# Expert tiles with silu in PSUM, a norm moved to ScalarE, a bias by matmul, and a re-spread chain

## What was changed

`silu` writes its result back into the gate's PSUM bank, except for the shared expert's tile (the last of each half), which goes to `hid` as before. `t1` reads PSUM, and is left out for the shared expert; its coefficient, 1.0, is no longer copied. TensorE waits for `t1`, not `silu`, before it reuses a gate bank. The second half's post norm is scaled by ScalarE in four operations, with a bias `nmr8` that VectorE makes. The value bias comes from full products: the layer norm's shift is added to the transposed rows by ScalarE, and a product of ones with the bias over 128 is accumulated in PSUM, in place of VectorE's add, for both halves. The steps of the second half's chain are put after other tiles.

```diff
+        nmr8 = sb("nmr8", [128, QT])
...
-        CW_GROUPS = [(0, 4, ME), (4, 8, ME), (12, 4, ME), (16, 3, MA), (19, 1, MA), (20, 1, D)]
+        CW_GROUPS = [(0, 4, ME), (4, 8, ME), (12, 4, ME), (16, 3, MA), (19, 1, MA)]
...
-        MOE_PE = {3: 12, 4: 13, 11: 22}
-        MOE_ACT = {4: 10, 5: 12, 6: 14, 12: 21}
-        MOE_DVE = {1: (3, 4), 2: (5, 6, 7, 8), 3: (10,), 6: (15,), 7: (16,), 8: (17,), 9: (18,), 10: (19,), 11: (20,), 12: (13,)}
+        MOE_PE = {4: 12, 5: 13, 13: 22}
+        MOE_ACT = {3: 5, 5: 10, 6: 12, 7: 14, 15: 21}
+        MOE_DVE = {1: (4,), 2: (5,), 3: (6, 7, 8), 4: (10,), 7: (15,), 8: (16,), 9: (17,), 10: (18,), 11: (19,), 12: (20,), 17: (13,)}
...
             for c in range(MOE_C):
                 if c == 2:
                     inv_root(8)
-                if c == 3:
+                if c == 4:
                     inv_root(9)
...
                     act.wait_ge(sem("oT"), h + 3)
-                    nc.scalar.mul(opT[:, :], b6[:, :], C["L1_xattn_ln_a_g"]).then_inc(sem("oT_sb"), 1)
+                    nc.scalar.activation(opT[:, :], b6[:, :], ACT.Identity, scale=C["L1_xattn_ln_a_g"],
+                                         bias=C["L1_xattn_ln_a_b"]).then_inc(sem("oT_sb"), 1)
+                elif i == 5:
+                    act.wait_ge(sem("nmr8"), 1)
+                    for q in range(QT):
+                        last = nc.scalar.activation(nrm[:, q, :], b6[:, q * D:(q + 1) * D], ACT.Identity, scale=lnrs[:, 8, q:q + 1],
+                                                    bias=nmr8[:, q:q + 1])
+                    last.then_inc(sem("a_nrm"), 1)
...
             def silu(c):
                 act.wait_ge(sem("gate_m"), c + 1)
-                if c >= 3:
+                to = gate_bank(c)
+                if c % MOE_T == MOE_T - 1:
+
                     act.wait_ge(sem("t2"), c - 2)
-                nc.scalar.activation(hid[:, c % 3, :], gate_bank(c), ACT.Silu, scale=1.0 / PROD).then_inc(sem("silu"), 1)
+                    to = hid[:, c % 3, :]
+                nc.scalar.activation(to, gate_bank(c), ACT.Silu, scale=1.0 / PROD).then_inc(sem("silu"), 1)
...
-            POST_DVE = {1: (0,), 2: (2,), 3: (1, 3, 4), 5: (5, 6), 6: (7, 8), 8: (10,), 11: (13,), 13: (15,), 14: (16,),
+            POST_DVE = {1: (0,), 2: (2,), 3: (4,), 5: (5, 6), 6: (7, 8), 8: (10,), 11: (13,), 13: (15,), 14: (16,),
...
-                    V.tensor_scalar(avg[:, 0, :], ones[:, :], C["L1_xattn_ln_a_b"], None, ALU.mult).then_inc(sem("shift_rows"), 1)
+
+                    V.tensor_scalar(R["L1_xattn_bv"], R["L1_xattn_bv"], 1.0 / D, None, ALU.mult).then_inc(sem("bv_part"), 1)
...
-                elif i == 1:
-                    dve.wait_ge(sem("bias_ps"), 1)
-                    link(V.tensor_tensor(R["L1_xattn_bv"], R["L1_xattn_bv"], b7[:, 0:D], ALU.add))
...
-                elif i == 3:
+                elif i == 4:
                     dve.wait_ge(sem("o1_ps"), h + 1)
-                    link(V.tensor_tensor(scr[:, :, :], rows_of(b6), over(R["L1_xattn_bv"]), ALU.add))
-                elif i == 4:
-                    norm_a(6 + 2 * h, scr)
+                    norm_a(6 + 2 * h, rows_of(b6))
+                elif i == 5 and h == 0:
+                    norm_b(6 + 2 * h, rows_of(b6), nrm)
                 elif i == 5:
-                    norm_b(6 + 2 * h, scr, nrm)
+                    dve.wait_ge(sem("ln_inv"), 9)
+                    V.scalar_tensor_tensor(nmr8[:, :], lnmv[:, 8, :, 0], -1.0, lnrs[:, 8, :], ALU.mult, ALU.mult).then_inc(sem("nmr8"), 1)
                 elif i == 6:
+                    if h:
+                        dve.wait_ge(sem("a_nrm"), 1)
...
-                V.tensor_tensor(hid[:, c % 3, :], hid[:, c % 3, :], cw_tiles(h, t, 1)[:, 0, :], ALU.mult).then_inc(sem("t1"), 1)
+                if t == MOE_T - 1:
+                    return
+                if c >= 3:
+                    dve.wait_ge(sem("t2"), c - 2)
+                V.tensor_tensor(hid[:, c % 3, :], gate_bank(c), cw_tiles(h, t, 1)[:, 0, :], ALU.mult).then_inc(sem("t1"), 1)
...
-            POST_PE = {0: 0, 1: 1, 2: 3, 9: 12, 11: 13, 20: 22}
+            POST_PE = {0: 0, 2: 3, 9: 12, 11: 13, 20: 22}
...
-                elif i == 1 and h == 0:
-                    pe.wait_ge(sem("shift_rows"), 1)
-                    T.matmul(b7[:, 0:D], avg[:, 0, :], wv1[:, :], start=True, stop=True).then_inc(sem("bias_ps"), 1)
                 elif i == 3:
                     pe.wait_ge(sem("oT_sb"), 3 + h)
+                    pe.wait_ge(sem("bv_part"), 1)
                     for q in range(QT):
-                        last = T.matmul(b6[:, q * D:(q + 1) * D], opT[:, q * D:(q + 1) * D], wv1[:, :], start=True, stop=True)
+                        o = b6[:, q * D:(q + 1) * D]
+                        T.matmul(o, ones[:, :], R["L1_xattn_bv"], start=True, stop=False)
+                        last = T.matmul(o, opT[:, q * D:(q + 1) * D], wv1[:, :], start=False, stop=True)
...
-                if c >= 3:
+                if c >= 3 and (c - 3) % MOE_T == MOE_T - 1:
                     pe.wait_ge(sem("silu"), c - 2)
+                elif c >= 3:
+                    pe.wait_ge(sem("t1"), c - 2 - (c - 2) // MOE_T)
```

More of the change, by code:

```diff
@@ L348, in _ @@
                             rows = cw_dram[h, 0:NE, :].rearrange("(t e) q -> e t q", e=2)[e, t0:t0 + n, :]
-                        elif w == MA:
+                        else:
                             rows = cw_dram[h, NE:NE + NA, :].rearrange("(t e) q -> e t q", e=4)[e, t0 - 16:t0 - 16 + n, :]
-                        else:
-                            rows = cw_dram[h, NE + NA:NE + NA + 1, :]
                         sp.dma_start(cw_tiles(h, t0, n)[e * w:(e + 1) * w], rows.unsqueeze(0).broadcast_to([w, n, QH])).then_inc(
@@ L1151, in t1 @@
                         dve.wait_ge(sem(f"cw_in{h}_{k}"), 16 * (D // w))
-                V.tensor_tensor(hid[:, c % 3, :], hid[:, c % 3, :], cw_tiles(h, t, 1)[:, 0, :], ALU.mult).then_inc(sem("t1"), 1)
+                if t == MOE_T - 1:
[3 more added lines that the diff above has]
+                V.tensor_tensor(hid[:, c % 3, :], gate_bank(c), cw_tiles(h, t, 1)[:, 0, :], ALU.mult).then_inc(sem("t1"), 1)
             def t2(c):
-                dve.wait_ge(sem("t1"), c + 1)
+                dve.wait_ge(sem("t1"), c + 1 - (c + 1) // MOE_T)
                 dve.wait_ge(sem("up"), c + 1)
```

## The program it belongs to

```python
x = x + tanh(g_xattn[0]) * L0_xattn(layernorm(x), ctx)
x = x + tanh(g_ffn[0]) * L0_ffn(layernorm(x))
x = x + tanh(g_xattn[1]) * L1_xattn(layernorm(x), ctx, mask)
x = x + tanh(g_ffn[1]) * L1_ffn(layernorm(x))

def L1_xattn(text, audio, mask):          # ends in a layer norm of its own
    t = layernorm(text) * ln_t_g + ln_t_b
    a = layernorm(audio) * ln_a_g + ln_a_b
    q, k, v = t @ Wq + bq, a @ Wk + bk, a @ Wv + bv
    w = softmax(where(mask == 0, -1e9, q @ k.T * scale))
    return layernorm(w @ v) * ln_p_g + ln_p_b

def L1_ffn(x):                            # 32 experts of width 64, 16 anchors of width 32, 1 shared of width 64
    cw = top-6 routing weights of sigmoid(x @ gate_weight.T), in 2 of 4 groups, sum scaled to 0.2
    routed = sum_e cw[:, e] * ((silu(x @ w_gate[e]) * (x @ w_up[e])) @ w_down[e])
    shared = (silu(x @ shared_w_gate) * (x @ shared_w_up)) @ shared_w_down
    anchor = the same form, with the one anchor of the first choice
    return routed + shared + 0.1 * anchor
```

## Where the time went without the edit

| what | value |
|---|---|
| time, median of 3 runs | 525.69 us (525.41 to 526.46) |
| the profiled execution, its own time | 523.44 us |
| its span | 521.6 us |
| PE busy | 466.8 us, 89% |
| DVE busy | 399.7 us, 77% |
| ACT busy | 361.6 us, 69% |
| POOL busy | 212.9 us, 41% |
| attention ends, VectorE takes the row sums (L882) | at 414.04 us |
| the value-bias add of half 1 on VectorE (L1046) | 0.69 us, at 419.62 us |
| the coefficients of half 1 leave for memory (L339) | at 460.60 us |
| the last tile's t1 (L1152), t2 (L1160) | at 514.14 and 514.87 us |

### Profiler output for the unedited kernel

The page is one execution under the profiler, slowest core; times in us unless marked ns, Lnnn a source line. Parts: engine busy times, 40 slices in busy tenths (PEclk is TensorE's granted clock), DMA queues, the critical chain, the costliest instruction groups (busy, mean ns, idle before and its releaser), DMA issues.

```text
span 521.6 us, 10964 instructions
## 1 busy us (share of the span) xinstructions
PE 466.8 (89%) x4281; PEld 300.6 (58%) x4281; DVE 399.7 (77%) x875; ACT 361.6 (69%) x657; POOL 212.9 (41%) x202
## 2 busy tenths in 40 slices
PE   2857799999989999999999999899899879679996
PEld 1313466666666765566676556576577645346664
DVE  3599699988776759966797998688855586997764
ACT  2863389999877765568999567878799835265553
POOL 3944889899621135510102552011000044256554
PEclk9978899999999999999999999999999997999999
DMA  8435412223247000002100000000099000049700
GB/s 296 101 56 91 100 31 42 42 46 58 42 97 148 1 1 1 1 1 72 35 1 1 1 1 2 1 1 1 13 195 220 11 1 2 1 96 204 156 1 21
DMA packets 48452, 28.60 MB, mean 55 GB/s; under 512 B 35757, under 2 KB 41361, under 8 KB 48145
## 3 DMA queue, kind: packets, MB, share of 16 engines
q1 hardware_dynamic: 47536, 24.76, 22.8%
q10 hardware_dynamic: 864, 3.15, 1.7%
HBM read 20.43 MB, written 0.79 MB: 41 GB/s over the span
## 4 chain that ended last, share of the span: by engine, by line
PE 57%; DVE 21%; ACT 6%; POOL 5%; DMA 4%; SPq 3%; issue 3%; POOLq 0%; DVEq 0%; ACTq 0%
PE acc L1338 6%; PE acc L1340 6%; PE acc L1339 6%; PE bk L1269 6%; PE sco L1304 6%; PE sco L1306 6%; PE sco L1305 6%; DVE p_lo L860 5%; DVE mx L864 3%; DMA c_key<-p_lo 3%; POOL h_key L400 2%; ACT p_hi L643 2%; PE sco L1486 2%; PE sco L1487 2%; PE sco L1488 2%
## 5 line engine op out<-in xcount | busy, mean ns | idle before, releaser
L860 DVE TENSOR_TENSOR p_lo<-p_f,p_hi 128x512 f16<-128x512 f32 x141 | 101.2, 732 | 42.9 <-ACT p_f L644 37.5
L864 DVE TENSOR_REDUCE mx<-bk 128x1 f32<-128x512 f32 (+1 forms) x156 | 97.1, 661 | 14.0 <-PE bk L1269 13.7
L445 POOL TENSOR_TENSOR p_lo<-p_f,p_hi 128x512 f16<-128x512 f32 x63 | 76.0, 1210 | 52.3 <-ACT p_f L644 52.2
L481 POOL TENSOR_TENSOR p_lo<-p_f,p_hi 128x512 f16<-128x512 f32 x42 | 48.9, 1165 | 107.2 <-ACT p_hi L703 107.2
L643 ACT ACTIVATE p_hi<-sco 128x512 f16<-128x512 f32 (+1 forms) x102 | 60.8, 596 | 44.0 <-PE sco L1306 32.8
L643 ACT ACTIVATE p_hi<-sco,ck 128x512 f16<-128x512 f32 (+1 forms) x102 | 70.5, 691 | 26.1 <-PE sco L1306 23.7
L1338 PE MATMUL acc<-h_val,p_hi 128*128 128x128 f16 (+1 forms) x408 | 73.6, 219 | 7.6 <-DVE p_lo L860 5.1
L1338 PE MATMUL acc<-c_val,p_hi 128*128 128x129 f16 (+1 forms) x408 | 74.6, 219 | 3.3 <-DVE p_lo L860 1.8
L1339 PE MATMUL acc<-c_val,p_hi 128*128 128x128 f16 (+1 forms) x408 | 74.5, 220 | 0.0
L1340 PE MATMUL acc<-c_val,p_lo 128*128 128x129 f16 (+1 forms) x408 | 74.4, 219 | 0.0
L1339 PE MATMUL acc<-h_val,p_hi 128*128 128x128 f16 (+1 forms) x408 | 73.5, 219 | 0.0
(11 more groups left out here) (292 smaller groups left out, 1169.8 us busy)
## 6 DMA issues: line engine op xcount, KB each, us to landing
ctx_nat<-in_ctx_dram ACTq DMA_DIRECT2D x2, 1024.0 KB, 9.1
ctx_nat<-cw_rows SPq DMA_DIRECT2D x2, 1024.0 KB, 14.1
h_val<-cw_rows SPq DMA_DIRECT2D x2, 1024.0 KB, 14.0
ctx_nat<-cw_rows SPq DMA_DIRECT2D x2, 512.0 KB, 6.4
c_val<-cw_rows SPq DMA_DIRECT2D x2, 512.0 KB, 18.3
h_val<-cw_rows SPq DMA_DIRECT2D x2, 512.0 KB, 6.5
h_key<-cw_rows SPq DMA_DIRECT2D x2, 512.0 KB, 19.4
c_val<-cw_rows SPq DMA_DIRECT2D x4, 192.0 KB, 17.1
```

The source lines that it names most:

```text
L445: nc.gpsimd.tensor_tensor(p_lo[:, c % GRP, :], p_f[:, c % GRP, :], p_hi[:, c % GRP, :], ALU.subtract).then_inc(sem("p_low_pool"), 1)
L481: nc.gpsimd.tensor_tensor(p_lo[:, s, :], p_f[:, s, :], p_hi[:, s, :], ALU.subtract).then_inc(sem("hid_lo"), 1)
L860: V.tensor_tensor(p_lo[0:n, s, :], p_f[0:n, s, :], p_hi[0:n, s, :], ALU.subtract).then_inc(sem("p_low"), 1)
L864: V.reduce_max(mx[:, j, g:g + 1], bank[:, 0:n], axis=AX.X).then_inc(sem("mx"), 1)
```

## Expected

In the expert stage the second half's chain first starves TensorE, later TensorE alone is the bound; 2.7 + 1.5 + 0.4 - 0.9 - 0.5 = 3.2 us less gives 522.5 us, range 520.2 to 524.6 us.

## Measured

The edit hardly moved the run time (-0.45%).

The changed kernel takes 522.24 us (median of 11 runs), beside 523.94 us for the kernel before (median of 11, the three first runs among them). The ratio measured is 0.9955, with a 95% interval of 0.9938 to 0.9973: faster by 0.45%, about 2.4 us. (The quotient of the two medians is 0.9968, 1.7 us, within that interval; what follows goes by the ratios.) The forecast was 522.5 us, 3.2 us less than the 525.69 us of the three first runs.

A forecast was written before the change was run, and what follows sets the result against it.

The forecast's parts named there:

- silu in PSUM: Second half's routing and nearby tiles: products with routing rows read PSUM, the 1.59 us one falls to 0.69 us; about 1.5 us gained.
- The earlier start of routing: Start of the expert stage: routing begins 1.3 us earlier with one tile (1.4 us of VectorE) more done; 2.7 us gained.
- the moved norm: Second half's post norm: 2.05 us leaves VectorE, which finishes tile 3 meanwhile; TensorE's 3.20 us wait at 429.78 us mostly goes.
- the stretch at a granted clock of 0.69: TensorE, after its 3.20 us wait at 429.78 us: this slow-clock stretch should mostly go along with the wait.
- The return of the coefficients: Second half's routing rows: coefficients leave about 1 us later, are wanted some 4 us sooner; a wait costing 0.5 us.
- The strongest way to lose: Tiles 21 and 25: later coefficient transposes and copy delay rows 4 us or more, giving 527 us; held unlikely, slower 0.06.
- The value bias: Extra TensorE pieces: 0.7 us net lost in the attention stage and 0.2 us in the second half's chain.
- The last tile: End of the expert stage: the last tile has no product with routing rows; about 0.4 us gained.

## Review

### Why the prediction was right, and which of its terms were mis-sized

The prediction said 522.5 us, 3.2 us less than before; 522.24 us was measured, a gain of 2.4 us by the ratio 0.9955. The direction and the mechanism held: the second half's chain of norm, logits and routing held VectorE and starved TensorE, and the change shortened it. Two terms were mis-sized, in opposite directions, and the credit among the parts was wrong. Without the late return of the coefficients the gain is 5.4 us (the 2.4 us and the 3.0 us found below), where the prediction's terms without it add up to 3.7 us; the return took 3.0 us, where it allowed 0.5 us. That the two errors nearly cancel is luck. So is it that 522.24 lies only 0.3 us from 522.5: the kernel before came to 523.94 us over all runs, not to the 525.69 us that the forecast started from.

**The main cause of the gain is silu in PSUM.** With that part alone in the kernel before, the time is 0.9950 of before (0.9932 to 0.9969), as much as with the whole change. With silu back in SBUF and all else changed it is 0.9986 (0.9964 to 1.0009). The product of silu with the routing rows had two SBUF inputs. When GpSimd worked on SBUF at the same time, it took 1.59, 1.02 and 0.92 to 0.95 us in place of 0.69 us; reading silu from PSUM it took 0.67 to 0.69 us throughout. A product with one of GpSimd's subtractions beside it, before and after:

```profile
439.56 1.59 DVE L1152 TENSOR_TENSOR hid<-hid,ctx_nat 128x512 f32<-128x512 f32 x1
...
439.44 1.16 POOL L481 TENSOR_TENSOR p_lo<-p_f,p_hi 128x512 f16<-128x512 f32 x1 [2.04 <-ACT p_hi L703]
```

```profile
439.25 0.67 DVE L1166 TENSOR_TENSOR hid<-acc,ctx_nat 128x512 f32<-128x512 f32 x1
...
439.16 1.16 POOL L480 TENSOR_TENSOR p_lo<-p_f,p_hi 128x512 f16<-128x512 f32 x1 [1.03 <-ACT p_hi L712]
```

Before, GpSimd's subtraction ran from 439.44 to 440.60 us, and the product begun at 439.56 us ended at 441.15 us, 0.55 us behind it. After, the product ran its 0.67 us while the subtraction went on, from 439.16 to 440.32 us. The Trainium skill's page "SBUF — State Buffer", section "SBUF: two separate sides", says that a VectorE operation with two SBUF inputs and a GpSimd operation that reads SBUF take turns on one pair of ports by an exclusive lock: the one that comes second waits until the first has ended. The trace agrees with it, but for the 0.55 us, which are a little less than a whole product of 0.69 us.

The prediction gave this 1.5 us of 3.2. Alone it gave 2.6 us; taken out of the whole change it cost 1.6 us, with an interval of about as much. In the kernel with silu in PSUM alone the coefficients left 3.77 us sooner after the end of attention, and 1.26 us of these lie behind the start of routing, as much as the products of 1.59 and 1.02 us there lost (0.92 + 0.33 us). The other 2.51 us lie ahead of it. The power of four elements per partition in the layer norms took 1.38 us beside such a product and takes 1.01 us beside one that reads PSUM, and so the steps that wait for it start sooner. And 1.38 us of the 2.51 us lie between the end of TensorE's long wait and routing (8.62 us before, 7.24 us in that kernel), where the granted clock was 0.50 from 430 to 436 us before and 1.00 in that kernel. How much of them is the clock's was not separated.

**The earlier start of routing.** The prediction put routing 1.3 us earlier, with one tile of 1.4 us more done, through the moved norm and tile 3 in front of the next step. Counted from the end of attention, routing began after 24.36 us before and after 22.32 us now: 2.0 us earlier, and with one tile more done. That the stretch at a granted clock of 0.69 would go was right (1.00 after). But the moved norm is not what did it: with the norm back on VectorE the kernel takes 0.9951 of before, the same time within the intervals. The 2.05 us that were counted for it had GpSimd's subtraction beside them from 423.88 us on; with silu in PSUM alone, where the subtraction began only 0.3 us before the end of the norm, the same norm took 1.11 us. And the new places alone, in the kernel before, give 1.0015: they fill TensorE's gap near 427 us, and give it back at tile 25.

**The return of the coefficients: 0.5 us expected, 2.31 us of idle time and 3.0 us of time measured.** This is the step that failed. The prediction took 14.0 us from issue to landing for the second group of the coefficients' copies, put their rows near 479 us in the kernel before, 3.7 us ahead of the tile that wants them (tile 25), and from there expected a wait that costs 0.5 us. But 14.0 us is the median of two transfers of 1024 KB. What tile 25 waits for is the last of them to land, and the longest of the four transfers into `h_val` took 15.9 us before and 17.1 us after:

```profile
DMA to landing us min/median/max: 5.5/9.7/15.9
...
482.73 0.68 DVE L1152 TENSOR_TENSOR hid<-hid,h_val 128x512 f32<-128x512 f32 x1
```

```profile
DMA to landing us min/median/max: 5.0/9.2/17.1
```

If the longest is the last one issued, the rows were there at 481.3 us before (an estimate: 465.4 + 15.9), only 1.4 us ahead of the product of tile 25 at 482.73 us. The same sum gives 484.2 us after (467.1 + 17.1), where the product started at 484.35 us, and it comes within 0.2 us of the product in each of the four other kernels in which tile 25 waits: 485.5 us with the new places alone (485.56 us), 484.5 us with silu back in SBUF (484.56 us), 483.6 us with the norm back on VectorE (483.64 us), 480.4 us with the coefficients sent earlier (480.51 us). The coefficients left 0.54 us later than before, counted from the end of attention, not 1 us; but VectorE was ready for tile 25 5.1 us sooner (63.6 us after the end of attention, 68.7 us before), not 4 us. Tile 25 waited 4.99 us and TensorE idled for 1.25 + 1.06 us. With the transposes and the copy of the coefficients one and two tiles earlier, nothing else changed, the wait is 0.70 us and the kernel takes 0.9897 of before, 3.0 us less than the changed kernel. With no rows to wait for at all it takes 0.9880. The strongest way to lose that the prediction named, a late return of the coefficients, is what took back, by these ratios, more than half of what the rest of the change won (3.0 of 2.4 + 3.0 us), though not with the delay of 4 us that it named.

**The value bias.** The prediction put it at 0.7 us in attention. The products with the bias and the value weights of the first half take 344.45 to 346.30 us, 1.85 us, where 0.95 us and 0.28 us were spent before: 0.62 us net. But a wait of 0.59 us for VectorE that stood in the same tiles at 350.67 us is gone, so that attention pays about nothing for it. In the chain of the second half the statistics begin 6.48 us after the end of attention, 6.30 us before: 0.2 us, as forecast.

**The last tile.** From the start of VectorE's last operation of tile 40 to the start of its last operation of all it was 5.48 us and is 5.02 us: 0.46 us, against 0.4 us forecast.

**The 1.74 us that attention is longer in the profile** are nearly all the clock's. TensorE waits 1.70 us for VectorE between the third and fourth phase in the kernel before and after alike, but in the profiled execution of the changed kernel the granted clock then fell (0.50 from 340 to 342 us), and not in that of the kernel before. I put that at 1.5 us of the 1.74 us (the scores behind the transposes start at 343.14 us in place of 341.74 us, with 0.28 us of products fewer ahead of them and 0.16 us brought along from earlier). With the norm back on VectorE it did not fall; the earlier start of routing is therefore counted from the end of attention. Why it falls in some executions and not in others was not tried. Executions differ there by other things too: with silu in PSUM alone attention ended at 416.06 us without that fall, late by the same 2.0 us already at 332 us.

### What to carry to other kernels

An operand of VectorE's elementwise work that ScalarE has just made from PSUM may as well stay in PSUM: beside a busy GpSimd that spares both engines the slow pairs (0.67 us in place of up to 1.59 us here), for no instruction more. Its price is that the bank comes free only after VectorE's product. When a chain's result goes out to memory and comes back, look for the slack of the return in the last transfer to land, not in the median one, before moving its start behind other work; a shorter chain moves the need forward at the same time. And try each part of a joint change alone: here one part carried the gain, one (the norm) was worth nothing measurable, and one (the new places) cost as much as it gave.

### What the runs showed of the hardware

GpSimd's small operations were slower beside VectorE's product of two SBUF inputs as well: the power of 128x4 elements took 1.38 us before and 1.01 us after the products had moved to PSUM. The lines of GpSimd before and after:

```profile
421.91 1.38 POOL L378 TENSOR_TENSOR lnrs<-lnve,mhalf 128x4 f32<-128x4 f32 x1 [0.94 <-DVE lnve L756]
```

```profile
423.84 1.01 POOL L377 TENSOR_TENSOR lnrs<-lnve,mhalf 128x4 f32<-128x4 f32 x1 [1.03 <-DVE lnve L765]
```

The granted clock of TensorE was not the same each time behind gaps of like length. Behind an idle time of 3.20 us it was at half (1.2 of 2.4 GHz) from 430 to 436 us in the kernel before; behind 2.55 us with silu in PSUM alone it stayed whole, and behind 2.40 us of idle time with silu back in SBUF it was 0.63 from 488 to 492 us. Behind the 1.70 us between the phases it fell in three of the eight profiled executions, to a mean of 0.81 from 336 to 345 us, and stayed at 1.00 in five.
